# Four expert tiles computed inside the last four turns of the batch pipeline of an AdaLN block

**Profiler page.** One profiled execution on the slowest core, in us unless ns is written; L12 is line 12 of the kernel. 1 busy time (PEld: TensorE's weight loads), 2 busy tenths in 40 slices (PEclk: granted clock), 3 DMA queues, 4 the chain that ended last, 5 costly groups with the idle time before them and its releaser, 6 DMA issues.

```text
span 211.1 us, 6243 instructions
## 1 busy us (share of the span) xinstructions
PE 180.7 (86%) x1345; PEld 156.2 (74%) x1346; DVE 133.9 (63%) x762; ACT 141.0 (67%) x461; POOL 120.4 (57%) x140
## 2 busy tenths in 40 slices
PE   0877878999999999997776999999999999999600
PEld 0644546888878788885555999999999999999500
DVE  1775799989999999889776367744443434444200
ACT  2236757899999999986675675756657566676300
POOL 7222483115555555554547378888778777877640
PEclk9999999999999999999575599999999999999975
DMA  5518361125992978764756634477764555333100
GB/s 157 184 53 267 118 189 37 50 46 184 86 285 77 287 135 266 180 205 104 101 167 165 199 117 42 55 139 138 138 126 78 103 81 96 37 28 26 14 0 0
DMA packets 30569, 25.14 MB, mean 119 GB/s; under 512 B 3976, under 2 KB 28112, under 8 KB 30544
## 3 DMA queue, kind: packets, MB, share of 16 engines
q1 hardware_dynamic: 22784, 17.34, 33.8%
q0 software_dynamic: 7472, 7.39, 18.1%
q10 hardware_dynamic: 288, 0.13, 0.2%
HBM read 15.34 MB, written 9.95 MB: 120 GB/s over the span
## 4 chain that ended last, share of the span: by engine, by line
PE 62%; DVE 13%; issue 6%; DMA 6%; ACT 5%; POOL 3%; ACTq 0%; DVEq 0%; POOLq 0%; SPq 0%
PE ps L1031 15%; PE ps L1042 13%; PE ps L1082 5%; DMA out_dram<-res,dst_no 4%; PE ps L1109 3%; PE ps L1059 3%; PE ps L1119 3%; PE ps L1073 3%; PE ps L1070 3%; PE ps L1103 3%; PE ps L1108 2%; DMA wmod_sb<-in_L_wmod_dram 2%; PE ps L1018 2%; PE ps L1124 2%; PE ps L1130 2%
## 5 line engine op out<-in xcount | busy, mean ns | idle before, releaser
L473 POOL DMA_INDIRECT out_dram<-res,dst_no x39 | 61.7, 1582 | 16.8 <-issue 13.3
L550 ACT ACTIVATE actT<-ps,b1T 128x128 f32<-128x128 f32 x156 | 44.5, 368 | 26.6 <-PE ps L1031 26.2
L509 POOL DMA_INDIRECT row_table<-rows,row_no x32 | 31.8, 993 | 29.8 <-DVE row_no L859 22.3
L1031 PE MATMUL ps<-tT,w_tile 128*128 128x128 f32 x312 | 43.4, 285 | 0.2 <-DVE w_tile L927 0.2
L1042 PE MATMUL ps<-w_sb,actT 128*128 x312 | 42.4, 280 | 0.5 <-ACT actT L550 0.5
L1031 PEld LDWEIGHTS ps<-tT,w_tile 128*128 128x128 f32 x312 | 39.7, 200 | 1.1 <-issue 0.7
L1042 PEld LDWEIGHTS ps<-w_sb,actT 128*128 128x128 f32 x312 | 38.5, 194 | 1.0 <-issue 0.9
L927 DVE COPY w_tile<-w_sb 128x512 f32 x36 | 15.8, 440 | 16.0 <-issue 12.0
L483 POOL TENSOR_TENSOR gain<-silu_u,inv 128x256 f32<-128x256 f32 x16 | 10.0, 626 | 26.0 <-DVE inv L734 26.0
L935 DVE TENSOR_TENSOR dst_no<-got,skip 128x1 uint32<-128x1 f32 x39 | 6.2, 160 | 25.3 <-PE ps L1044 18.9
L1119 PEld LDWEIGHTS ps<-gate_sb,h2T 128*128 128x128 f32 x64 | 10.5, 216 | 8.1 <-ACT h2T L615 3.9
(11 more groups left out here) (178 smaller groups left out, 408.7 us busy)
## 6 DMA issues: line engine op xcount, KB each, us to landing
got<-row_table SPq DMA_DIRECT2D x39, 129.0 KB, 2.4
w_sb<-in_L_ffn_w_dram SPq DMA_DIRECT2D x16, 256.0 KB
out_dram<-x_sb SPq DMA_DIRECT2D x16, 128.0 KB, 4.7
rows<-mod_rows SPq DMA_DIRECT2D x16, 128.0 KB, 6.4
row_table<-got POOLq DMA_DIRECT2D x4, 258.0 KB, 5.0
gateB<-mod_rows SPq DMA_DIRECT2D x4, 256.0 KB, 4.1
x_sb<-in_L_attn_x_dram SPq DMA_DIRECT2D x1, 1024.0 KB, 7.8
out_dram<-res,dst_no POOLq DMA_INDIRECT x39, 3.3
```

The costliest lines, as they stand in the source:

```text
L473: nc.gpsimd.indirect_dma_start(out=out_rows, out_offset=bass.IndirectOffsetOnAxis(ap=dst_no[:, s:s + 1], axis=0), in_=res[:, s, :], in_off ...
L509: nc.gpsimd.indirect_dma_start(out=table, out_offset=bass.IndirectOffsetOnAxis(ap=row_no[:, s, n:n + 1], axis=0), in_=rows[:, s, n, :].bit ...
L550: last = nc.scalar.activation(actT[:, s, ch * P:(ch + 1) * P], hid_ps[:, k % PAIR, ch * P:(ch + 1) * P], ACT.Gelu, bias=b1T[:, bass.ds(e * ...
L1031: last = nc.tensor.matmul(hid_ps[:, k % PAIR, ch * P:(ch + 1) * P], w1_tile[:, s, ch * P:(ch + 1) * P], tT[:, s, :], start=True, stop=True)
```

**Starting point.**

- measured, median of 3 runs: 212.41 us (211.0 to 212.84)
- profiled execution, its own time: 212.9 us
- span of the profile: 211.1 us
- PE busy: 180.7 us (86%)
- PEld busy: 156.2 us (74%)
- DVE busy: 133.9 us (63%)
- ACT busy: 141.0 us (67%)
- POOL busy: 120.4 us (57%)
- chain that ended last: PE 62%; DVE 13%; issue 6%; DMA 6%; ACT 5%; POOL 3%

**Computes.**

```python
mod = (_silu(c) @ wmod).reshape(16, 6, 1, -1)
sa, ca, ga, sb, cb, gb = (mod[:, n] for n in range(6))
ga, gb = (... sign kept, absolute value at least 0.25 ...)
h = _layernorm(x) * (1 + ca) + sa                 # x: 16 x 256 x 128
x = x + ga * attention(h, Wq, Wk, Wv, Wu, Wo)     # linear attention, 16 heads of 8
h = _layernorm(x) * (1 + cb) + sb
# feed forward, 8 experts, 128 -> 512 -> 128, each token goes to one expert:
router_probs = softmax(h @ gate_w)
expert_idx = argmax(router_probs)
expert_w = router_probs[expert_idx]
y = gelu(h @ w1[e] + b1[e]) @ w2[e] + b2[e]       # e = expert_idx
x = x + gb * expert_w * y
```

**Patch.** Planning moves up by one turn (9 batches instead of 10, 10 tiles instead of 12), and the first fetches with it. In each of turns 20 to 23 one tile is transposed and multiplied by w1 (in two halves around the routing matmuls), gelu is applied, and from turn 21 on the tile before it is multiplied by w2; in turns 22 and 23 VectorE and GpSimd finish and scatter tiles 0 and 1. The gelu table is loaded at the end of turn 19, and the exponentials of turns 20 to 23 are worked out from tanh, as (1+t)/(1-t). The w1 copies of VectorE run three tiles ahead instead of two. The gate gb is spread over the partitions once, in four DMAs, and GpSimd copies it into the rows in each turn; before, each turn had a DMA for it.

```diff
@@ -46,22 +46,27 @@
 PAIR = 2
 STEPS = 8
 X_FIRST = (0, 1, 2, 4, 8)
-EARLY_BATCHES = 10
-EARLY = 12
+EARLY_BATCHES = 9
+EARLY = 10
 assert EARLY * P + EXPERTS * (P - 1) <= EARLY_BATCHES * SEQ
-LOADS = EARLY
+LOADS = 12
 TRI = 3
 LAST_TURN = BATCHES + STEPS - 1
 PLAN_TURN = EARLY_BATCHES + STEPS
 REST_TURN = LAST_TURN - 1
-WEIGHT_TURNS = (PLAN_TURN + 1, PLAN_TURN + 1, PLAN_TURN + 2)
 FETCH_TURN = PLAN_TURN + 1
 FETCHES = 3
-PLAN_PARTS = 7
+TILE_TURN = PLAN_TURN + 3
+WEIGHT_TURNS = (TILE_TURN - 1, TILE_TURN, TILE_TURN + 1)
+DRAIN_TILES = LAST_TURN + 1 - TILE_TURN
+DRAIN_WEIGHTS = TRI + DRAIN_TILES - 1
+DRAIN_RES = DRAIN_TILES - 2
+PLAN_LATE = ((1, 2), (3, 4), (5,), (6,))
 GROUP = 4
 GROUPS = BATCHES // GROUP
 ZERO_TURN = 4
-AHEAD = 2
+GATE2_TURN = 5
+AHEAD = 3

 LN1_LO, LN2_LO, HEAD_LO, NRM = 0, T, 2 * T, 2 * T + T * HEADS
 ROOT_SEED = 0x5F3759DF
@@ -168,6 +173,7 @@
         gate_abs = sb("gate_abs", [BATCHES, 2, D])
         mod_rows = sb("mod_rows_sb", [BATCHES, 2, D])
         gateB = sb("gateB", [P, BATCHES, D])
+        gate2B = sb("gate2B", [P, BATCHES, D])
         wo_gate = sb("wo_gate", [P, BATCHES, D])

         x_sb = sb("x_sb", [P, BATCHES, T, D])
@@ -202,6 +208,9 @@
         onehot = sb("onehot", [P, RING, T, EXPERTS], BF16)
         logit_d = sb("logit_d", [P, RING, T, EXPERTS])
         probs = sb("probs", [P, RING, T, EXPERTS])
+        less = sb("less", [P, T, EXPERTS])
+        less_up = sb("less_up", [P, T, EXPERTS])
+        exps = sb("exps", [P, T, EXPERTS])
         psum_w = sb("psum_w", [P, RING, T])
         place = sb("place", [P, T, EXPERTS])
         place1 = sb("place1", [P, T, EXPERTS])
@@ -263,7 +272,7 @@

         hid_ps = ps[:, 0:PAIR, :]
         tT_ps = ps[:, 5, 0:P]
-        y_ps = ps[:, 2:4, 0:D]
+        y_ps = ps[:, 2::4, 0:D]


         c_loaded, wmod_loaded, w_loaded = sem("c_loaded"), sem("wmod_loaded"), sem("w_loaded")
@@ -272,6 +281,7 @@
         x_loaded = [sem(f"x_loaded{b}") for b in X_FIRST]
         mod_stored = sem("mod_stored")
         gate_spread = [sem(f"gate_spread{g}") for g in range(GROUPS)]
+        gate2_spread = [sem(f"gate2_spread{g}") for g in range(GROUPS)]

         consts = sem("consts")
         b2_step, b1T_ready, b1T_done = sem("b2_step"), sem("b1T_ready"), sem("b1T_done")
@@ -294,8 +304,7 @@
         h2_ready, h2_done, token_put = sem("h2_ready"), sem("h2_done"), sem("token_put")
         logit_ready, top_step, logit_d_done = sem("logit_ready"), sem("top_step"), sem("logit_d_done")
         probs_done, onehot_done, rank_ready = sem("probs_done"), sem("onehot_done"), sem("rank_ready")
-        weight_step = sem("weight_step")
-        gate_put = [sem(f"gate_put{s}") for s in range(RING)]
+        weight_step, exp_step = sem("weight_step"), sem("exp_step")
         place_step, row_no_done = sem("place_step"), sem("row_no_done")
         scattered = [sem(f"scattered{s}") for s in range(RING)]

@@ -348,21 +357,6 @@
                              b2_part[:, n, :]).then_inc(b2_moved, 16)

             def turn(t):
-                if t.live(5):
-
-                    b, s = t.b(5), t.slot(5)
-                    sp.wait_ge(x2_done, b + 1)
-                    sp.dma_start(out_b[bass.ds(b, 1)].rearrange("o p t d -> p (o t) d"), x2_sb[:, s, :, :]).then_inc(x2_stored[s], 16)
-                if t.live(6):
-
-                    b, s = t.b(6), t.slot(6)
-                    if not (isinstance(b, int) and b < RING):
-                        sp.wait_ge(scattered[s], 16 * (T * t.lap(6) + 1))
-                    sp.dma_start(rows[:, s, :, ROW_G:ROW_G + D],
-                                 mod_dram[bass.ds(b, 1), D:2 * D].partition_broadcast(P).to_broadcast([P, T, D])
-                                 ).then_inc(gate_put[s], 16)
-                    if t.loop is not None:
-                        load_expert(t.b(8))
                 if at(t, FETCH_TURN):
                     for s in range(RING):
                         sp.wait_ge(scattered[s], 16 * (T * len(range(s, EARLY_BATCHES, RING)) + 1))
@@ -370,7 +364,19 @@
                 if t.loop is None and t.first >= FETCH_TURN:
                     for j in range((t.first - FETCH_TURN) * FETCHES, min((t.first - FETCH_TURN + 1) * FETCHES, EARLY)):
                         fetch(j, j)
-
+                if t.live(5):
+
+                    b, s = t.b(5), t.slot(5)
+                    sp.wait_ge(x2_done, b + 1)
+                    sp.dma_start(out_b[bass.ds(b, 1)].rearrange("o p t d -> p (o t) d"), x2_sb[:, s, :, :]).then_inc(x2_stored[s], 16)
+                for g in range(GROUPS):
+                    if at(t, GATE2_TURN + g // 2):
+                        sp.dma_start(gate2B[:, g * GROUP:(g + 1) * GROUP, :],
+                                     mod_dram[g * GROUP:(g + 1) * GROUP, D:2 * D].partition_broadcast(P)).then_inc(gate2_spread[g], 16)
+                if t.live(6):
+
+                    if t.loop is not None:
+                        load_expert(t.b(8))
             def fetch(j, s):

                 row = sp.value_load(first_i[0:1, bass.ds(j, 1)], min_val=0, max_val=EXPERTS * TOKENS - P)
@@ -388,6 +394,8 @@
             for s in range(RING):
                 sp.wait_ge(scattered[s], 16 * (T * (BATCHES // RING) + 1))
             sp.wait_ge(plan_done, 2)
+            for j in range(EARLY, LOADS):
+                fetch(j, j)
             with sp.Fori(1, TILES // LOADS) as lap:
                 for s in range(LOADS):
                     sp.wait_ge(res_done, LOADS * (lap - 1) + s + 1)
@@ -498,26 +506,36 @@
                         pool.wait_ge(scattered[s], 16 * (T * t.lap(7) + 1))
                     nc.gpsimd.tensor_copy(rows[:, s, :, ROW_TOK:ROW_TOK + 1].rearrange("p t o -> p (t o)"),
                                           token_no[:, bass.ds(b, 1), :].rearrange("p o t -> p (o t)")).then_inc(token_put, 1)
+                    if isinstance(b, int) and b == 0:
+                        pool.wait_ge(gate2_spread[0], 16)
+                    if t.loop is not None and t.first == FILL:
+                        for g in range(1, GROUPS):
+                            pool.wait_ge(gate2_spread[g], 16)
+                    nc.gpsimd.tensor_copy(rows[:, s, :, ROW_G:ROW_G + D],
+                                          gate2B[:, bass.ds(b, 1), :].to_broadcast([P, T, D])).then_inc(token_put, 1)
                 if t.live(8):

                     b, s = t.b(8), t.slot(8)
                     pool.wait_ge(h2_done, b + 1)
-                    pool.wait_ge(token_put, b + 1)
-                    pool.wait_ge(gate_put[s], 16 * (t.lap(8) + 1))
+                    pool.wait_ge(token_put, 2 * b + 2)
                     wait_apart(pool, row_no_done, b + 1, pool_passed)
                     for n in range(T):
                         nc.gpsimd.indirect_dma_start(
                             out=table, out_offset=bass.IndirectOffsetOnAxis(ap=row_no[:, s, n:n + 1], axis=0),
                             in_=rows[:, s, n, :].bitcast(U32), in_offset=None).then_inc(scattered[s], 16)
+                if at(t, TILE_TURN + 2):
+                    for s in range(RING):
+                        pool.wait_ge(x2_stored[s], 16 * (BATCHES // RING + 1))
+                for j in range(DRAIN_RES):
+                    if at(t, TILE_TURN + 2 + j):
+                        scatter(j, j)

             turns(pool, turn)


-            for s in range(RING):
-                pool.wait_ge(x2_stored[s], 16 * (BATCHES // RING + 1))
-            for j in range(EARLY):
+            for j in range(DRAIN_RES, LOADS):
                 scatter(j, j % TRI)
-            with pool.Fori(EARLY // TRI, TILES // TRI) as lap:
+            with pool.Fori(LOADS // TRI, TILES // TRI) as lap:
                 for s in range(TRI):
                     scatter(TRI * lap + s, s)
             for s in range(TRI):
@@ -590,15 +608,13 @@
                         nc.scalar.activation(xn2[:, s % PAIR, n, :], x2_sb[:, s, n, :], ACT.Identity,
                                              scale=inv[:, ip, LN2_LO + n:LN2_LO + n + 1],
                                              bias=shift[:, ip, LN2_LO + n:LN2_LO + n + 1]).then_inc(xn2_done, 1)
-                for j in range(TRI):
-                    if at(t, WEIGHT_TURNS[j]):
-                        first_weights(j)
-                if at(t, LAST_TURN):
-                    rows_T(1, 1)
                 if t.live(8):
                     b, s = t.b(8), t.slot(8)
                     sc.wait_ge(logit_d_done, b + 1)
-                    nc.scalar.activation(probs[:, s, :, :], logit_d[:, s, :, :], ACT.Exp).then_inc(probs_done, 1)
+                    if t.loop is None and t.first >= TILE_TURN:
+                        nc.scalar.activation(probs[:, s, :, :], logit_d[:, s, :, :], ACT.Tanh, scale=0.5).then_inc(probs_done, 1)
+                    else:
+                        nc.scalar.activation(probs[:, s, :, :], logit_d[:, s, :, :], ACT.Exp).then_inc(probs_done, 1)
                     sc.wait_ge(h2_ready, b + 1)
```

(119 more changed lines are left out.)

**Outcome.** Faster: a run takes 1.3% less time than it did.

With the change the kernel took 209.59 us (median of 20 runs, 207.59 to 211.49) against 211.76 us before (median of 20 runs, 210.75 to 214.06). The ratio is 0.9872, 95% interval 0.9848 to 0.9896, so it is 1.3% faster. The forecast was 209.0 us.

A forecast was written before the change was run, and what follows sets the result against it. The prediction took the expert tiles on TensorE to bound the kernel after the last turn, GpSimd close behind. 5 us gained in the tail plus about 1 at its start, minus 2 to 3 in the turns: 209.0 us, range 204 to 214.

The forecast's parts named there:

- what the tiles in turns 20 to 23 are worth: Tail after the last turn: tile work moved into turns 20 to 23 gains 5 us there, minus 2 to 3 in the turns.
- the longer turns: Turns 20 to 23: they end 1 to 2 us later if the clock is back by turn 22, 4 to 6 at half.
- The pace: GpSimd's output scatters after the turns: 38 left at 1.9 to 1.95 us each, some 73 us where 39 took 78.
- The rival way to a slower kernel: GpSimd's gate copy holds VectorE up 0.25 us in 16 turns, 4 us; 215 us at half clock; slower by over 1%: 0.16.

**Why the time was right and the reason was not.**

**The main cause: the w1 copies three tiles ahead.** VectorE's copies of w1 run three tiles ahead of TensorE, where they ran two ahead. This constant alone, put into the kernel before, took it to 0.9875 (0.9836 to 0.9915) of its time; the whole change is at 0.9872 (0.9848 to 0.9896); and the whole change with the constant put back is at 0.9979 (0.9950 to 1.0008), no measurable gain. The prediction's sum did not have this part at all. It forecast 209.0 us and 209.59 us were measured, because it gave the gain to another part; that the two are so close is luck. The gain itself was forecast at 3.4 us, from a three-run median of 212.41 us, and the medians of 20 runs lie 2.2 us apart.

**How it works.** VectorE does, in program order, the w1 copy for a tile to come and then the scaling of a finished tile, which must wait until an earlier scatter has landed and freed its buffer. With a lead of two, what holds VectorE up holds up the copy that TensorE needs next. In the kernel before, one wait of 1.10 us for a scatter ended with TensorE 0.13 us late at w1, and that tile took 2.28 us in place of 1.96. With a lead of three VectorE still waited (0.84 us in a like stretch) and TensorE kept 1.96 us. From 142 us on, TensorE took over 2.1 us for a tile five times in the kernel before, five times in the whole change with the lead of two, and never with the lead of three in either. In four of the first five w1 started right behind its copy (0.14 to 0.16 us); two of the four go back to a scatter, two to an idle time of VectorE ahead of the copy that was longer than usual (0.82 and 0.97 us) for a reason that stays open, as does the cause of the fifth. Waits of VectorE from 140 to 192 us, in the kernel with the whole change:

```profile
DVE w_tile L970 <- issue: 11.6, 24, 0.8
DVE dst_no L978 <- DMA out_dram<-res,dst_no: 10.6, 11, 2.5
DVE dst_no L978 <- PE ps L1089: 5.5, 10, 0.7
```

and in the kernel before:

```profile
DVE dst_no L935 <- PE ps L1044: 15.2, 24, 1.0
DVE w_tile L927 <- issue: 10.0, 22, 0.5
...
DVE dst_no L935 <- DMA out_dram<-res,dst_no: 2.4, 2, 1.3
```

Columns are the total, the number and the longest wait. Before, VectorE mostly waited for TensorE (15.2 us); after, for scatters to land (10.6 us) and for its register loads (11.6 us). TensorE now runs ahead, and GpSimd is mostly at its own floor of 1.56 us for a scatter plus 0.30 of issue: 27 of its 37 intervals are at most 1.90 us, where 14 of 38 were before.

**The step that failed: what the tiles in turns 20 to 23 are worth.** The prediction gave them 5 us behind the turns, minus 2 to 3 us in them. Beyond the rest they gave nothing that shows: the lead of three and the earlier planning, without any further tile in the turns, took the kernel before to 0.9822 (0.9773 to 0.9871), and the changed kernel with tiles in the last two turns only took 209.55 us. One saved scatter (2.0 us) and the later start of the scatters (1.7 us) nearly cancel. TensorE's own lead was partly lost as well: it came to the bias of tile 3 at 125.35 us in place of 128.12, 2.8 us earlier, but to that of tile 10 at 141.59 in place of 142.86, 1.3 us earlier. In between it waited twice for VectorE to take up a finished tile (0.47 and 0.88 us), as VectorE itself waited for scatters to land (2.16 and 2.45 us); the second time:

```profile
140.60 1.15 PE L1087 MATMUL ps<-w_sb,actT 128*128 x8 [0.88 <-DVE res L980]
```

**The step that was mis-sized: the longer turns.** It was said that the turns end 1 to 2 us later if the clock comes back. They ended 1.7 us later, but the turns from 19 to 23 grew by 2.8 us (16.9 to 19.8), and 1.1 us of this was hidden, as turn 19 came earlier. A lower clock did not make them grow: it was higher than before (see below). What shows is the order on VectorE: w1 copy, its register load and the scaling stand ahead of the row places, which the next turn waits for. In turn 21 this costs 1.2 us between the reciprocal and the row places (1.57 us in place of 0.38). With this work moved behind them, the turns took 17.5 us and the kernel 205.93 us, ratio 0.9732 (0.9656 to 0.9808). In that execution the granted clock was also 1.00 from 110 to 120 us, and the one of four runs with a mean granted clock of 0.949 took 209.60 us. So the 1.2 us are shown, and the rest of this gain may be the clock's. The prediction counted TensorE's time in the turns and never asked where in its order VectorE takes the new work.

**The pace, right by number and wrong by reason.** 38 scatters at 1.9 to 1.95 us were forecast, and 1.931 us measured in the profiled execution. The forecast took the closer pace to come by itself once tiles are moved ahead. With the tiles moved and the lead back at two, the same 37 intervals were 1.982 us (127.74 to 201.08). That GpSimd alone sets the new pace is not shown: with plain stores in place of the scatters the kernel after gained 3.2 us and the kernel before 2.2 us, a difference within the noise.

**The clock.** The granted clock before was 0.50 (the 1.2 GHz level) to 0.69 from 110.3 to 122.3 us. After the change it was 1.00 up to 110 us, then 0.82 and 0.84 up to 120. That is worth some 1.1 us in the turns: in the execution with the lead put back to two, whose program is the same as the changed one's through all the turns, the clock was 0.50 from 105 to 115 us, and turns 19 to 23 took 20.9 us (104.26 to 125.18) in place of 19.8. It does not carry the gain of the change: its three runs with a mean granted clock of 0.948 or 0.949, where the profile of the kernel before has 0.942, took 209.26, 209.64 and 210.54 us.

**The rival way to a slower kernel did not happen.** It was that GpSimd's gate copies hold VectorE up, at 0.25 us a turn. With the gate moved by a DMA per turn again the ratio was 0.9881 (0.9834 to 0.9928), the same within the interval. The copy takes 0.39 us, and from turn 14 to turn 15 it is 5.2 us with it and without it (79.48 to 84.69 and 79.27 to 84.47). The multiply of row places that was to show the effect is unchanged; in the kernel after it reads:

```profile
L869 DVE TENSOR_TENSOR place<-place,onehot x16: 174/317/610, 45.8 to 121.8; 128x16 f32<-128x16 f32 x16
```

It is lengthened by GpSimd's gain multiply, as before. By the Trainium skill, SBUF — State Buffer, section "Who interferes with whom", a VectorE instruction with two inputs in SBUF contends with a GpSimd instruction that reads SBUF. The trace agrees for this line: 0.38 us beside the gain multiply at 92.90 us in the kernel before, 0.18 at 111.90 us in the same kernel, where GpSimd has none.

**Earlier planning.** The prediction's sum has no term for it. Alone, planning after nine batches in place of ten brought the kernel before to 0.9892 (0.9857 to 0.9928). The trace shows 0.7 us of it from turn 16 to turn 19 and 1.0 us in all by the last turn; where the rest of its 2.3 us came from stays open. The parts do not add up to the whole: as far as the intervals tell, the tiles in the turns, with VectorE's work in the place it has, use up about what the planning gives.

**What to carry to other kernels.**

When an engine does in one program order both a preparation for another engine and a step that waits for a buffer to come free, price the lead in tiles: here the third tile of lead alone was worth 1.25%, and the large rearrangement without it 0.2%, within the noise. Read a change's constants as closely as its new code, and look in the trace for the tiles that take longer than the usual one and what stood ahead of them. When work is moved into idle time, ask for each engine where in its order it lands: the same instructions a few places later took 1.2 us out of one turn, and the kernel came out another 1.4% faster in the three of four runs that also kept the higher clock.

**What the runs showed of the hardware that was not expected.**

Ahead of each w1 copy VectorE loads the expert's number into a register, and in the late tiles it is idle for 0.47 us there, more than the 0.43 us that the copy takes. A short stall of TensorE went with more than itself: with a 0.13 us late start of w1 the next two products took 1.10 (the late start counted in) and 1.00 us on the chain, where 0.89 each is usual, 0.32 us more in all; the runs do not show why:

```profile
154.97 1.10 PE ps L1031 x8
156.07 1.00 PE ps L1042 x8
...
157.25 0.89 PE ps L1031 x8
```

The table load of ScalarE took 1.28 us in both kernels, and one load, at 103.47 us, served tanh and gelu in turns 20 to 23.
